# Output phase with eight blocks in flight and three buffers of result rows

**Trace summary.** One profiled execution on the slowest core, in us unless ns is written; L12 is line 12 of the kernel. 1 busy time (PEld: TensorE's weight loads), 2 busy tenths in 40 slices (PEclk: granted clock), 3 DMA queues, 4 the chain that ended last, 5 costly groups with the idle time before them and its releaser, 6 DMA issues. The chain is left out here.

```text
span 3522.5 us, 56503 instructions
## 1 busy us (share of the span) xinstructions
PE 3085.2 (88%) x22241; PEld 1353.5 (38%) x22241; DVE 2554.2 (73%) x2736; ACT 1423.8 (40%) x2843; POOL 1728.2 (49%) x1113
## 2 busy tenths in 40 slices
PE   2678889899989987998999999999999999957992
PEld 1334434344434432433433333333333333324661
DVE  8888887675554455779878977877987898616773
ACT  0000000000000003666666666666666666745661
POOL 0000000000321113776888699877699869763665
PEclk9778999999999997999999999999999999988996
DMA  9898876678667944440000000000000000002224
GB/s 376 349 391 366 349 308 267 282 296 302 254 261 292 359 155 167 160 164 13 29 18 18 7 24 17 11 8 7 7 17 18 11 2 17 9 26 93 74 74 154
DMA packets 157501, 506.75 MB, mean 144 GB/s; under 512 B 20081, under 2 KB 66298, under 8 KB 112326
## 3 DMA queue, kind: packets, MB, share of 16 engines
q1 hardware_dynamic: 111400, 448.58, 32.9%
q10 hardware_dynamic: 33024, 31.47, 2.7%
q0 software_dynamic: 12816, 23.11, 2.0%
HBM read 426.31 MB, written 75.37 MB: 142 GB/s over the span
## 5 line engine op out<-in xcount | busy, mean ns | idle before, releaser
L1223 DVE TENSOR_REDUCE unit_max<-ps_max 128x2 f32<-128x1024 f32 (+2 forms) x1088 | 1225.9, 1171 | 297.4 <-PE ps_max L1452 254.1
L998 POOL TENSOR_TENSOR chunk_sum<-chunk_sum,probs 128x1024 f32<-128x1024 f32 x480 | 1132.3, 2359 | 287.8 <-ACT probs L1093 277.1
L1093 ACT ACTIVATE probs<-ps_ring 128x512 f32<-128x512 f32 x2112 | 1089.8, 596 | 440.2 <-PE ps_ring L1471 408.1
L566 PE MATMUL ps_gather<-ring,keep_attended 128*128 128x512 f32 x1688 | 789.8, 625 | 140.1 <-DMA ring<-in_adj 121.4
L1471 PE MATMUL ps_ring<-q_stack,keep_shared 97*128 97x512 f16 x2112 | 673.9, 385 | 27.7 <-ACT probs L1093 22.2
L1486 PE MATMUL ps_acc<-probs,keep_shared 128*32 128x256 f32 (+1 forms) x8448 | 566.8, 386 | 0.0
L566 PEld LDWEIGHTS ps_gather<-ring,keep_attended 128*128 128x128 f32 x1688 | 332.6, 202 | 541.7 <-issue 541.7
L367 DVE TENSOR_TENSOR work<-work,ring 128x2048 f32<-128x2048 f32 x195 | 446.6, 2290 | 34.5 <-DMA ring<-in_adj 30.7
L342 POOL DMA_DIRECT2D scratch_lower<-lower x13 | 7.3, 560 | 805.0 <-ACT lower L484 805.0
L1452 PE MATMUL ps_max<-k_heads,q_heads 32*128 32x512 f16 (+3 forms) x2176 | 276.0, 378 | 69.9 <-DVE unit_max L1223 48.5
L1495 PE MATMUL ps_acc<-probs,keep_ones_heads 128*32 128x256 f32 (+1 forms) x4224 | 327.9, 380 | 0.0
(11 more groups left out here) (243 smaller groups left out, 2667.5 us busy)
## 6 DMA issues: line engine op xcount, KB each, us to landing
ring<-in_adj SPq DMA_DIRECT2D x302, 1024.0 KB, 13.9
keep_shared<-in_adj SPq DMA_DIRECT2D x45, 1024.0 KB, 10.8
scratch_slots<-empty_rows SPq DMA_DIRECT2D x16, 2080.0 KB, 14.3
moe_x_rows<-scratch_slots SPq DMA_DIRECT2D x39, 260.0 KB, 2.7
moe_parts<-scratch_parts SPq DMA_DIRECT2D x32, 256.0 KB, 4.2
x_in<-in_x SPq DMA_DIRECT2D x16, 256.0 KB, 13.3
x_in<-in_x ACTq DMA_DIRECT2D x16, 256.0 KB, 7.5
work<-in_cos ACTq DMA_DIRECT2D x16, 256.0 KB, 4.1
```

The lines of the kernel that those rows point to most:

```text
L566: last = nc.tensor.matmul(bank[:], support[:, s * SUB + c, :], tile_of[g, is_again][:, c * BT:(c + 1) * BT], start=(first and c == 0), sto ...
L998: steps.then(nc.gpsimd.tensor_tensor(totals, totals, weights, ALU.add))
L1093: nc.scalar.activation(probs[:, q % SLOTS, i, kv, :, lo:], halves(bank)[:, :, lo:], ACT.Exp, scale=SCALE).then_inc(ring_read, 1)
L1223: nc.vector.tensor_reduce(unit_max[:, half % 2, heads, s % 2, unit], ps_max[:, base:base + HEADS, at:at + width], AX_X, ALU.max).then_inc( ...
```

**Timings so far.**

| | before |
|---|---|
| median of 3 runs | 3518.84 us (3518.19 to 3521.54) |
| the profiled execution's own time | 3524.27 us |
| its span | 3522.5 us |
| TensorE busy in the span | 3085.2 us (88%) |
| VectorE busy | 2554.2 us (73%) |
| ScalarE busy | 1423.8 us (40%) |
| GpSimd busy | 1728.2 us (49%) |
| moved by DMA | 506.75 MB, mean 144 GB/s |
| 3212 to 3473 us: TensorE, VectorE, GpSimd busy | 245.45, 190.04, 168.50 us of 261 |
| 3473 to 3522.5 us: TensorE, VectorE, GpSimd busy | 0.00, 12.77, 20.60 us of 49.5 |

**Computes.**

```python
probs = jax.nn.softmax(flat @ router_w.T, axis=-1)
tp, ti = jax.lax.top_k(probs, TOPK)                      # TOPK = 2
tp = tp / (jnp.sum(tp, axis=-1, keepdims=True) + 1e-09)
weights = jnp.sum(tp[..., None] * jax.nn.one_hot(ti, NE, dtype=flat.dtype), axis=1)
out = jnp.zeros_like(flat)                               # 8192 x 128
for e in range(NE):                                      # NE = 8
    hh = jax.nn.silu(flat @ w1[e].T) * (flat @ w3[e].T)
    out = out + weights[:, e:e + 1] * (hh @ w2[e].T)
return x + out.reshape(Bx, Tx, Cx)
```

**Patch.** The number of buffers of result rows goes from two to three, with the row tile, its index tile and the wait for a free buffer following it; the number of blocks in flight in the output phase goes from four to eight. The point at which TensorE turns a group's results and VectorE scales them stays where it was.

```diff
@@ expert_stage @@
-    BUFFERS = 2
-    PB = 4
+    BUFFERS = 3
+    PB = 8
...
-        y_rows = sb("y_rows", [P, 2, SUB, C])
-        y_index = sb("y_index", [P, 2, SUB], mybir.dt.uint32)
+        y_rows = sb("y_rows", [P, BUFFERS, SUB, C])
+        y_index = sb("y_index", [P, BUFFERS, SUB], mybir.dt.uint32)
         parts = sb("parts", [P, PB, TOPK, BT])
...
             def scale_parts(g):
                 dve.wait_ge(x_loaded[g % XB], 16 * (g // XB + 1))
-                if g >= 2:
+                if g >= BUFFERS:
                     dve.wait_ge(y_scattered[g % BUFFERS], 16 * SUB * (g // BUFFERS))
-                nc.vector.tensor_copy(y_index[:, g % 2, :], x_rows[:, g % XB, :, C + 1])
+                nc.vector.tensor_copy(y_index[:, g % BUFFERS, :], x_rows[:, g % XB, :, C + 1])
                 dve.wait_ge(y_turned, g + 1)
-                nc.vector.tensor_tensor(y_rows[:, g % 2], split(ps_y[:]),
+                nc.vector.tensor_tensor(y_rows[:, g % BUFFERS], split(ps_y[:]),
                                         x_rows[:, g % XB, :, C:C + 1].to_broadcast([P, SUB, C]), ALU.mult
                                         ).then_inc(y_scaled, 1)
```

**Predicted.** The prediction took nearly full DMA engines to bound the output phase: 1.3 us start, 40.5 us transfers and about 4 us behind the last load, near 46 us against 48, a 2.3 us gain; forecast 3516.5 us, range 3513.5 to 3519.5 us.

**Outcome.** The edit hardly moved the run time (-0.3%).

| | before | after |
|---|---|---|
| median of the runs | 3521.97 us (7 runs) | 3509.57 us (7 runs) |
| lowest and highest | 3518.19, 3526.34 us | 3503.55, 3516.80 us |
| ratio, after to before | | 0.997, 95% interval 0.9959 to 0.998 |
| span of the profiled execution | 3522.5 us | 3510.7 us |
| first scatter starts at | 3214.1 us | 3211.7 us |

The kernel is 0.30% faster, some 10.5 us by the ratio (0.003 x 3522). The two traces differ by 11.8 us of span. Of this 9.4 us lie in the output phase, and 2.4 us were already there when the first result was scattered, before any line that the change touches had an effect. From first to last scatter both kernels take 257.0 us.

The account below looks back on a forecast made before the run.

Parts of the forecast that it names:

- The third buffer of result rows is worth zero: Tail of the expert stage: removing two buffer waits, 5.5 us together, gains zero, since GpSimd's 16 scatters take as long.
- Eight blocks take the wait for a store to one round in place of three: Output phase: with four blocks the load chain waits for stores, 2.2 and 6.3 us; eight leave one round of waiting.
- The DMA engines are nearly full, with 40.5 us of work that stays as it is: Output phase: load and store queues took 50.0% and 26.4% of 16 engines over 53 us, so 40.5 us remain.
- the 1.3 us ahead and the 4 us behind: Output phase: about 1.3 us until data flow; about 4 us of last add, residual add and store after the last load.
- A gain of over 7 us needs the transfers to be about 35 us: Output phase: such a gain needs transfers quicker, from 40.5 to about 35 us; chance 0.05 for faster by over 0.2%.
- its 2.3 us: Output phase: predicted gain, from about 48 us between first load and last store to near 46 us.
- The way to slower: Output phase: queued loads delay first stores, the ninth block's load waits, some 2 us lost, 3521 us; slower by over 0.2%: 0.03.

**Why the prediction was wrong.**

The main cause of the measured outcome: with four blocks in flight, a buffer was loaded again only when the store from it had landed, and this wait kept the DMA engines from being fed. Three such waits stood in the chain of the output phase (2.18, 6.33 and 3.69 us), each followed by a fresh load of 4.6 to 5.0 us; with eight blocks one is left (8.19 us). The output phase, from its first load to the end of the span, fell from 49.25 to 39.8 us, and the kernel with it by 0.30% (ratio 0.997, interval 0.9959 to 0.998). Two experiments show it. With the eight blocks alone the phase was 39.8 us and the ratio 0.9975 (0.996 to 0.999). With four buffers kept and only the wait for the store taken away, by a result tile of its own, the phase was 40.4 us (one run; kernels with four blocks and the wait had 49.25 and 48.2 us).

Point by point:

- "The third buffer of result rows is worth zero": right. It does take away VectorE's 5.5 us of waits, but GpSimd's scatters take 257.0 us from first to last with two buffers and with three, and with the third buffer alone the ratio was 1.0009 (0.9997 to 1.0021).
- "Eight blocks take the wait for a store to one round in place of three": right, the chain shows it.
- "The DMA engines are nearly full, with 40.5 us of work that stays as it is": this step failed. It took the packet time of two queues, added it, and laid it down as the least time of the transfers. The sum was neither fixed nor a floor. It fell to 36.9 us, all of it in the loads' packets (26.5 to 23.0 us; the stores' stayed at 14.0 us). And packets overlap on an engine: in the middle 24 us of the phase the share of packet time was 1.08 to 1.10. The prediction counted from the first load to the landing of the last store, about 48 us before; the kernel after took 37.9 us for it. Less the 1.3 us ahead and the 4 us behind, which the trace bears out (first packet 0.95 us after the first issue, last store landed 4.4 us after the last load), this leaves 32.6 us for the transfers, 8 us less than the 40.5 us in the sum.
- The trace of before had the sign. The two rows below are its output phase in 40 slices of 1.24 us: the busy share of the DMA engines in tenths (9 is 90% or more), and GB/s. In the slices with a 9 the rate lies anywhere from 151 to 401 GB/s, so a high share of packet time does not mean that an engine moves what it can. Counted from the packets of both traces, fewer than 8 were on their way at once for 6.7 us before and 1.7 us after: the engines were fed in bursts. The 12.59 MB at the 382 GB/s of the middle of the kernel after are 33 us, near the 32.6 us above.

```profile
DMA  0999996758799999899389999959997589926330
GB/s 5 248 331 321 396 389 213 216 134 283 239 374 277 239 336 209 259 383 351 94 98 319 401 368 393 151 192 377 343 327 289 165 277 375 329 70 195 107 105 0
```

- "A gain of over 7 us needs the transfers to be about 35 us": the condition was right, and it was met, with 32.6 us of elapsed time (the summed packet time, 36.9 us, did not fall that far). The chance of 0.05 for it was far too small, as it rested on the failed step.
- The forecast of 3516.5 us was 6.9 us too high and the range of 3513.5 to 3519.5 us missed the 3509.57 us. That it was not more is luck: the prediction took its 2.3 us off a median of three runs, 3518.84 us, and the median of seven is 3521.97 us, from which the same gain gives 3519.7 us. The gain itself was 9.4 us in the phase. The range was also narrow for a kernel of which 19 other runs go from 3510.95 to 3530.59 us; the traces' first scatters lie anywhere from 3203.6 to 3217.5 us, before the change acts.
- The way to slower, sixteen queued loads that make the first stores land late, so that the ninth block's load waits while the queue runs dry: the first half happened, the second did not. A load took 5.4 us in the median against 4.2 us before, a store 6.8 us against 3.7 us. The first store landed 8.1 us after its issue, and the ninth block's load was issued at its landing, 3484.4 us. But in the stretch from 3478.9 to 3486.9 us the DMA engines moved 379 GB/s, as loads and stores that were already queued kept them busy.

The Trainium skill, "DMA: Bandwidth & Descriptors", section "Issuing engines are not separate DMA queues", says that DMAs of all issuing engines run on the same 16 DMA engines and interleave. The trace agrees for the stores, which took 6.8 us against 3.7 us with more loads queued beside them. The loads don't show it: with 14 of the 16 stores left out a load took 5.5 us in the median, with all of them 5.4 us.

What stays open is why a load's packet took less time when more was queued. The loads' packets took 26.5 and 25.3 us in the two kernels with four blocks, 25.0 us with at most two blocks loading, 23.5 us with four buffers free of the stores, 23.0 and 23.3 us in the two with eight blocks and 22.6 us with twelve (60.3% of 37.5 us); with all but two stores left out it was 24.0 us. The same number of blocks gives values up to 1.2 us apart, and no run isolates the reason.

**What to carry to other kernels.**

A busy share of the DMA engines is a sum of packet times, which overlap and stretch; before it is used as a floor, set the rate of the stretch beside the best rate that the same transfers reach anywhere in the trace. If the rate is well below it and the chain holds stores that free a buffer for a load, more buffers, or a store from another tile, give back more than the sum of packet times leaves (here 9.4 us, where that sum left 2.3 us). To measure a change of 10 us in a kernel of 3500 us, compare the stretch where it acts in each trace, and make one change at a time.

**What the runs showed of the hardware.**

VectorE's addition of the parts and GpSimd's residual addition take turns when both have work. Both read SBUF alone. In the kernel after, GpSimd's additions follow each other at 1.89 us, 1.26 us of work and 0.63 us between, and VectorE's, 0.69 us when alone, last up to 1.27 us, ending as GpSimd's next begins:

```profile
3495.12 1.10 DVE L1893 TENSOR_TENSOR moe_parts<-moe_parts 128x512 f32<-128x512 f32 x1 [0.79 <-DMA moe_parts<-scratch_parts]
3496.29 1.26 POOL L1752 TENSOR_TENSOR moe_parts<-moe_parts,keep_attended 128x512 f32<-128x512 f32 x1 [0.63 <-DVE moe_parts L1893]
3496.83 1.27 DVE L1893 TENSOR_TENSOR moe_parts<-moe_parts 128x512 f32<-128x512 f32 x1 [0.62 <-DMA moe_parts<-scratch_parts]
3498.18 1.26 POOL L1752 TENSOR_TENSOR moe_parts<-moe_parts,keep_attended 128x512 f32<-128x512 f32 x1 [0.63 <-DVE moe_parts L1893]
```

Here GpSimd's addition also waits for VectorE's of the same block, which alone could make the gaps. With twelve blocks in flight it had several blocks ready, worked without gaps, and each of its additions took longer instead, 1.70 us in the median against 1.26 us (min/median/max in ns):

```profile
L1752 POOL TENSOR_TENSOR moe_parts<-moe_parts,keep_attended x16: 1256/1703/1733, 3480.6 to 3507.5; 128x512 f32<-128x512 f32 x16
```

Twelve of them took 20.0 us, 1.67 us each. So the estimate for sixteen blocks is 27 to 30 us (16 x 1.67 and 16 x 1.89) of additions, close under the 33 us that the transfers take at 382 GB/s; the additions are the next limit once fewer bytes move, as with 14 of the 16 stores left out, where the phase still took 36.8 us and one stretch of 8 us had a DMA share of 0.38. The Trainium skill, "SBUF — State Buffer", section "SBUF: two separate sides", says that GpSimd and a VectorE operation with two SBUF inputs hold a shared port pair in turn, each for its whole instruction. The trace agrees that they hold each other up, with the stretched additions of both engines; but a pair of additions in 1.67 us is less than the 1.26 and 0.69 us that the two take alone, so by these durations some 0.3 us of a pair overlapped. No run moved one of the additions to another engine.
